# The last four strips of a convolution kernel in an order of their own: second sums also in the mixing banks, pixels in two banks, last band copies in stored rooms, GELU and taps by halves

## The chip, the cores and the metric

One Trainium2 chip, all 8 of its cores, one program on each. Every core computes 4 of the 32 images, and nothing is exchanged between cores. The time is that of the slowest core in device microseconds; lower is better.

## The reference, cut to what matters

x is 32 x 64 x 128 x 128, float32. Two layers, each added to its own input:

```python
x = x + conv3x3(sign(gn(x)), sign(w))          # layer 0, binarized
y = gn(x)                                      # group norm, groups of 2 channels
h = einsum('oc,bchw->bohw', w_in, y)           # 64 -> 256 channels
h = irfft2(rfft2(patches8x8(h)) * fft_params)  # per channel, 8 x 8 patches
h = conv3x3_depthwise(h, w_dw)                 # 256 channels, zero padding
g = gelu(h[:, :128]) * h[:, 128:]
x = x + einsum('oc,bchw->bohw', w_out, g)      # 128 -> 64 channels
```

## The kernel before, in words

A core works in strips of 8 image rows: 16 to an image, N = 64 in all, numbered 0 to 63 (LAST = 63, TAIL = 60). A strip of the 64-channel plane lies on 128 partitions (64 channels, even and odd rows) by 4 x 128 elements. X keeps 32 strips in 16 rooms of two strips each.

The work on a strip n is spread over the steps of one loop, written out for each engine with the same counter t, so that the order of each engine's queue is fixed by hand. In step t:

- Layer 0 of a strip 19 ahead (conv, L629), and the spectrum of strip t + 1 (turn and spectrum, L647 and L656).
- Strip t is mixed from 64 to 256 channels by TensorE in two units (mix, L663), into the two mixing banks of PSUM, mixed_h. ScalarE copies them to SBUF (copy_mixed, L478), and GpSimd multiplies them by the frequency gains (frame, L368) into filtered, a ring of 3 units. The first three strips are framed by VectorE straight from the banks (L821).
- Strip t - 1 is turned back to pixels by TensorE in four parts, two units by two channel halves c (pixels, L678), through one bank called fresh; ScalarE copies each part into plane, a ring of 4 strips (keep_pixels, L485). Two more copies of ScalarE close the ring at its ends (pad_top, pad_bottom).
- The depthwise 3 x 3 taps of strip t - 3. Channel half 0 (later under GELU): SP copies the plane's rows, shifted by 0, 1 and 2 rows, to band (copy_rows, L283; 4 DMAs for each shift, 12 for a strip, a ring of 2), and TensorE adds the taps with diagonal weights in the two banks sums[0] (pe_taps, L688): two of three columns of taps in the loop, all three from strip 60 on. Channel half 1: ScalarE writes the first tap to the two banks sums[1] (seed, L510), VectorE adds seven (L853), ScalarE makes the ninth product in product (multiply, L518), and GpSimd adds it (join, L376) in second.
- Strip t - 4: ScalarE's GELU into gate (L523), GpSimd's product of gate and second (gate_part, L381), TensorE's projection into the bank side (project, L714), ScalarE's copy of it (keep_projection, L539), GpSimd's addition to X (residual, L387), and SP's store to HBM (L328 to L330).

What orders this are semaphores that count strips or operations. kept counts the copies of pixels (4 to a strip), tapped VectorE's taps, started TensorE's taps, framed the framed units, gelu_done, joined, gated and result_done the strips. PSUM has eight banks: sums[0] and sums[1] two each, mixed_h two, fresh and side one each. All work that passes through side takes turns, numbered by bank_uses (L112).

The lines on which the steps around the change rest:

```python
# seed, L514: the second sums of the strip before must have been read
act.wait_ge(tapped, taps_done(n - 1, 1))
# multiply, L519
act.wait_ge(joined, n)
# upper_rows, L294: the band of two strips before must have been used
sp.wait_ge(started, n - BAND_RING + 1)
# start_taps, L702: after the GELU of the strip before has read sums[0]
if n > TAIL: pe.wait_ge(gelu_done, n)
```

In the kernel before, strips 60 to 63 run in the loop as well, with steps up to t = 66 in which ever fewer parts are left. Strip 63 is its own case: its first sums go to the mixing banks (last_taps, L710), its second sums are added by halves of 4 rows, and its join and gate are VectorE's (L902 to L912), by halves; the last projections go to side and fresh (L723).

## Time and profile before

| | |
|---|---|
| median of 3 runs | 971.91 us (971.65 to 972.82) |
| the profiled execution | 972.4 us |
| its slowest core's span, first to last instruction (core 2) | 970.6 us |
| spans of the 8 cores | 968.0 to 970.6 us |
| mean granted TensorE clock | 0.990 to 0.992 |
| busy: TensorE, VectorE, ScalarE, GpSimd | 94%, 87%, 73%, 74% |

All times in the rows further down are microseconds from the start of core 2's span. PE is TensorE's matmul, DVE is VectorE, ACT ScalarE, POOL GpSimd, SPq the queue of SyncE, which only issues DMAs here. A float32 matmul shows as two records. A line number is that of the kernel before.

### The profile page before, as it was taken

What the parts mean: (1) busy time and instruction counts of PE and PEld (TensorE: products, weight loads), DVE (VectorE), ACT (ScalarE), POOL (GpSimd) and SP (SyncE); (2) the same over time, 40 slices, a digit from 0 to 9 for tenths busy, and PEclk for the clock granted to TensorE, in tenths of its full rate; (3) what the DMA queues carried; (4) which work ended last, traced back from release to release, by engine and by line L of the source; (5) the groups of instructions that cost most, each with busy time, mean ns of one, the idle gap of its engine ahead of it and who ended that gap; (6) DMA issues with size and microseconds to landing.
All of it is one profiled execution on the core that took longest, in us unless ns stands there. A gap on an engine that the chain in (4) does not pass through costs nothing.

```text
span 970.6 us, 18335 instructions; the slowest of 8 cores (968.0 to 970.6 us)
## 1 busy us (share of the span) xinstructions
PE 914.1 (94%) x6814; PEld 530.1 (55%) x6814; DVE 846.3 (87%) x753; ACT 704.1 (73%) x1018; POOL 722.7 (74%) x379
## 2 busy tenths in 40 slices
PE   0889999999999999999999999999999999999975
PEld 0246655565565556555555655555556666666531
DVE  0563999998989999999999999999999999999975
ACT  3736778778777887877777777777777777777642
POOL 0002689888888988888888889888888888888852
PEclk9999999999999999999999999999999999999997
DMA  9909568777777878676676667555666666666743
GB/s 199 221 3 192 124 152 188 169 170 166 164 160 170 191 167 179 138 170 149 141 160 149 147 144 166 131 126 130 148 137 149 146 146 152 141 158 135 158 102 85
DMA packets 123836, 146.20 MB, mean 151 GB/s; under 512 B 16532, under 2 KB 99044, under 8 KB 123748
## 3 DMA queue, kind: packets, MB, share of 16 engines
q1 hardware_dynamic: 123748, 145.04, 67.7%
q8 instruction: 54, 0.88, 0.4%
q14 instruction: 34, 0.28, 0.1%
HBM read 25.96 MB, written 16.78 MB: 44 GB/s over the span
## 4 chain that ended last, share of the span: by engine, by line
PE 38%; POOL 34%; issue 13%; SPq 5%; DVE 4%; ACT 3%; DMA 2%; POOLq 0%; ACTq 0%; DVEq 0%
POOL filtered L372 14%; PE fresh L684 10%; PE sums L694 9%; POOL gate L385 8%; POOL second L379 8%; PE mixed_h L674 5%; PE side L719 3%; DVE sums L853 2%; SPq L287 2%; POOL X L389 2%; PE side L659 2%; PE side L641 2%; POOL X L393 2%; PE side L637 2%; SPq L306 2%
## 5 line engine op out<-in xcount | busy, mean ns | idle before, releaser
L853 DVE SCALAR_TENSOR_TENSOR sums<-plane,w_dw_sb,sums 128x1024 f32<-128x1024 f32 (+1 forms) x510 | 631.7, 1273 | 64.7 <-ACT sums L515 55.2
L684 PEld LDWEIGHTS fresh<-sq,filtered 128*128 128x128 f32 x2048 | 248.6, 191 | 103.6 <-ACT plane L493 54.8
L684 PE MATMUL fresh<-sq,filtered 128*128 128x128 f32 x2048 | 295.6, 287 | 8.0 <-ACT plane L493 8.0
L372 POOL TENSOR_TENSOR filtered<-copied_h,gains 128x1024 f32<-128x1024 f32 x122 | 289.3, 2372 | 4.6 <-PE fresh L684 2.9
L694 PE MATMUL sums<-band,diagonals 96*32 96x512 f32 x2064 | 234.5, 595 | 4.7 <-DVE gate L853 2.6
L493 ACT COPY plane<-fresh 128x512 f32<-128x512 f32 x256 | 150.8, 589 | 47.5 <-PE fresh L684 39.8
L389 POOL TENSOR_TENSOR X<-projected,X 128x512 f32<-128x512 f32 x63 | 80.7, 1282 | 132.9 <-ACT projected L542 132.9
L385 POOL TENSOR_TENSOR gate<-second,gate 128x1024 f32<-128x1024 f32 x63 | 149.2, 2369 | 12.6 <-ACT gate L527 3.2
L379 POOL TENSOR_TENSOR second<-product,second 128x1024 f32<-128x1024 f32 x63 | 150.7, 2392 | 0.0
L674 PE MATMUL mixed_h<-w_in_sb,spectra 64*128 64x256 f32 x1024 | 145.2, 402 | 0.9 <-DVE filtered L828 0.9
L482 ACT COPY copied_h<-mixed_h 128x1024 f32<-128x1024 f32 x122 | 122.5, 1004 | 22.6 <-PE mixed_h L674 22.6
L694 PEld LDWEIGHTS sums<-band,diagonals 96*32 96x32 f32 x2064 | 61.0, 109 | 130.0 <-issue 117.5
L674 PEld LDWEIGHTS mixed_h<-w_in_sb,spectra 64*128 64x128 f32 x1024 | 88.1, 186 | 39.3 <-issue 30.0
L520 ACT ACTIVATE product<-plane,w_dw_sb 128x1024 f32<-128x1024 f32 x64 | 73.7, 1151 | 44.9 <-POOL second L379 44.9
L853 DVE SCALAR_TENSOR_TENSOR second<-plane,w_dw_sb,sums 128x1024 f32<-128x1024 f32 (+1 forms) x65 | 81.8, 1260 | 0.1
L393 POOL TENSOR_TENSOR X<-from_side,X 128x512 f32<-128x512 f32 x45 | 58.3, 1294 | 30.1 <-ACT from_side L459 30.1
L515 ACT ACTIVATE sums<-plane,w_dw_sb 128x1024 f32<-128x1024 f32 x64 | 71.3, 1114 | 8.3 <-DVE second L853 7.8
L853 DVE SCALAR_TENSOR_TENSOR gate<-plane,w_dw_sb,sums 128x1024 f32<-128x1024 f32 x60 | 76.5, 1276 | 0.0
L719 PE MATMUL side<-gate,w_out_sb 128*64 128x512 f32 x252 | 68.7, 623 | 1.9
L542 ACT COPY projected<-side 128x512 f32<-128x512 f32 x63 | 36.9, 586 | 46.1 <-PE side L719 46.1
L659 PE MATMUL side<-sq,turned 128*128 128x128 f32 x512 | 67.8, 275 | 0.2 <-ACT stat L439 0.2
L530 ACT ACTIVATE gate<-gate 128x1024 f32<-128x1024 f32 x60 | 63.0, 1051 | 0.0
(82 smaller groups left out, 689.0 us busy)
## 6 DMA issues: line engine op xcount, KB each, us to landing
band<-plane SPq DMA_DIRECT2D x768, 130.0 KB, 2.4
X<-in_x SPq DMA_DIRECT2D x64, 256.0 KB, 5.5
result<-X SPq DMA_DIRECT2D x126, 128.0 KB, 2.5
stat_x<-in_x SPq DMA_DIRECT2D x32, 256.0 KB, 6.0
filtered<-in_w SPq DMA_DIRECT2D x1, 288.0 KB, 6.2
result<-X SPq DMA_DIRECT2D x4, 64.0 KB, 2.1
sq<-in_square SPq DMA_DIRECT2D x2, 64.0 KB, 6.5
w_in_sb<-in_w_in SPq DMA_DIRECT2D x1, 128.0 KB
```

What stands on the lines that cost most here:

```text
L372: nc.gpsimd.tensor_tensor(filtered[:, u % UNITS, :, :], copied_h[:, u % 2, :, :], gains[:, :].unsqueeze(1).broadcast_to([128, 4, 2 * HID]) ...
L379: nc.gpsimd.tensor_tensor(second[:, :, :], product[:, :, :], second[:, :, :], ALU.add).then_inc(joined, 1)
L385: nc.gpsimd.tensor_tensor(g, flat(second[:, :, :]), g, ALU.mult).then_inc(gated, 1)
L389: nc.gpsimd.tensor_tensor(flat(strip_x(n)), projected[:, :], flat(strip_x(n)), ALU.add).then_inc(result_done, 1)
L482: nc.scalar.copy(copied_h[:, u % 2].rearrange("p a b -> p (a b)"), mixed_h[:, :, :, :].rearrange("p a b c -> p (a b c)")).then_inc(copied, 1)
L493: nc.scalar.copy(plane[:, c, top:top + 4, 1:W + 1], fresh[:, :, :]).then_inc(kept, 1)
L659: last = nc.tensor.matmul(side[:, 128 * r:128 * r + 128], turned[:, r, :], to_spectrum, start=True, stop=True)
L674: last = nc.tensor.matmul(mixed_h[:, p, i, :], spectra[64 * p:64 * p + 64, n % 2, 2 * q + i, :], w_in_sb[64 * p:64 * p + 64, :], start=Tru ...
L684: last = nc.tensor.matmul(fresh[:, r, :], filtered[:, u % UNITS, 2 * (r % 2) + r // 2, HID * c:HID * c + HID], to_pixels, start=True, stop ...
L694: last = nc.tensor.matmul(rows[QUAD * g:QUAD * g + QUAD], diagonals[0:3 * QUAD, 4 * dx + g, :], band[0:3 * QUAD, n % BAND_RING, g, 4 * q:4 ...
L719: last = nc.tensor.matmul(side[64 * p:64 * p + 64, :], w_out_sb[:, :], rows[:, :, p, :], start=True, stop=True)
L853: nc.vector.scalar_tensor_tensor(out=goes, in0=window(n, c, tap, row, rows), scalar=w_dw_sb[:, c, tap:tap + 1], in1=there, op0=ALU.mult, o ...
```

## The change

The loops of all engines end one step earlier for strip 63's part (t up to 62), and everything from step 63 on is written out by hand for each engine.

- VectorE takes the second unit of strip 63's framing, straight from the mixing banks (in place of ScalarE's copy and GpSimd's product), after the sixth operation of strip 60. The mixing banks are then free.
- The second sums of strips 61 and 63 go to the mixing banks (second_sums), those of 60 and 62 stay in sums[1]. VectorE's order is a string: strip 60 whole, then 61 and 62 interleaved, then 62 and the two halves of 63 (L and R) interleaved.
- The pixels of strip 63 alternate between side and fresh.
- The band copies of strip 63 go to rooms 0 to 4 of X, once those are stored, and no longer wait for a place in band.
- The first sums of all tail strips are in sums[0]; the taps of 61 to 63 and their GELU run by halves of 4 rows, each half with a semaphore count of its own.
- The ninth product, the second sums' goal and the gate of strip 63 have places of their own, in copied_h and filtered. The join and gate of its upper half are GpSimd's, those of its lower half VectorE's. The last projections go to fresh and then side, and the last store is issued by ScalarE.

The helpers that count VectorE's operations now read one list, OPS. For strips before the tail they give the same counts. At the end of an image SP may copy a strip's lower rows one count of kept earlier (strip_ready).

```diff
+TAIL_ORDER = "0000000" "11111212122" "L2L2R2LRLRLRLRLRR"
+TAIL_STRIPS = {"0": (TAIL, 0, PS), "1": (TAIL + 1, 0, PS), "2": (TAIL + 2, 0, PS), "L": (LAST, 0, 4), "R": (LAST, 4, 4)}
...
+        def second_sums(n):
+            return mixed_sums if n in (TAIL + 1, LAST) else sums[1][:, :, :]
...
             if n % STRIPS == STRIPS - 1:
-                eng.wait_ge(kept, 4 * n + 4)
+                eng.wait_ge(kept, 4 * n + 3 + c)
...
             def upper_rows(n):
                 sp.wait_ge(kept, 4 * n + 3)
                 sp.wait_ge(top_padded, n // RING + 1)
-                if n >= BAND_RING:
+                if n == LAST:
+                    for room in range(5):
+                        sp.wait_ge(stored[room], 128)
+                elif n >= BAND_RING:
                     sp.wait_ge(started, n - BAND_RING + 1)
...
+            lower_rows(LAST - 1)
+            upper_rows(LAST)
+            lower_rows(LAST)
+            store(TAIL)
+            store(TAIL + 1)
+            sp.wait_ge(last_result, 1)
+            last_store(sp, 0)
+            store(TAIL + 2)
...
+            join(TAIL - 1)
+            gate_part(TAIL - 1)
+            frame(LAST, 0)
+            join(TAIL)
+            gate_part(TAIL)
+            residual(TAIL - 1)
+            residual(TAIL)
+            join(TAIL + 1)
+            gate_part(TAIL + 1)
+            join(TAIL + 2)
+            gate_part(TAIL + 2)
+            residual(TAIL + 1)
+            upper = last_second[:, 0:4, :]
+            pool.wait_ge(tapped, taps_done(LAST, 1, 0))
+            pool.wait_ge(last_product_done, 1)
+            nc.gpsimd.tensor_tensor(upper, last_product[:, 0:4, :], upper, ALU.add).then_inc(last_joined, 1)
+            pool.wait_ge(last_joined, 1)
+            pool.wait_ge(tail_gelu, 5)
+            nc.gpsimd.tensor_tensor(last_gate[:, 0:BANK], flat(upper), last_gate[:, 0:BANK],
+                                    ALU.mult).then_inc(last_gated, 1)
+            residual(TAIL + 2)
...
-                act.wait_ge(tapped, taps_done(n - 1, 1))
-                nc.scalar.activation(sums[1][:, :, :], window(n, 1, SEED_TAP, 0, PS), ACT.Copy,
+                if n == TAIL + 1:
+                    act.wait_ge(last_framed, 1)
+                elif n > TAIL + 1:
+                    act.wait_ge(tapped, taps_done(n - 2, 1))
+                else:
+                    act.wait_ge(tapped, taps_done(n - 1, 1))
+                nc.scalar.activation(second_sums(n), window(n, 1, SEED_TAP, 0, PS), ACT.Copy,
...
+            def tail_gelu_part(n, q):
+                act.wait_ge(tail_started, 2 * (n - TAIL - 1) + q + 1)
+                if n < LAST:
+                    act.wait_ge(side_full, USES[n + 3, "P"])
+                goes = (last_gate if n == LAST else gate)[:, BANK * q:BANK * q + BANK]
+                nc.scalar.activation(goes, flat(sums[0][:, 4 * q:4 * q + 4, :]), ACT.Gelu).then_inc(tail_gelu, 1)
...
+            seed(TAIL)
+            gelu(TAIL - 1)
+            copy_mixed(LAST, 0)
+            keep_pixels(LAST - 1, 0, 0)
+            multiply(TAIL)
+            keep_pixels(LAST - 1, 0, 1)
+            seed(TAIL + 1)
+            keep_pixels(LAST - 1, 1, 0)
+            keep_projection(TAIL - 1)
+            keep_pixels(LAST - 1, 1, 1)
+            keep_pixels(LAST, 0, 0, side_rows)
+            gelu(TAIL)
+            keep_pixels(LAST, 0, 1)
+            seed(TAIL + 2)
+            keep_pixels(LAST, 1, 0, side_rows)
+            multiply(TAIL + 1)
+            pad_bottom(LAST)
+            keep_pixels(LAST, 1, 1)
+            keep_projection(TAIL)
+            tail_gelu_part(TAIL + 1, 0)
+            seed(LAST)
+            tail_gelu_part(TAIL + 1, 1)
+            multiply(LAST)
+            multiply(TAIL + 2)
+            keep_projection(TAIL + 1)
+            tail_gelu_part(TAIL + 2, 0)
+            tail_gelu_part(TAIL + 2, 1)
+            tail_gelu_part(LAST, 0)
+            tail_gelu_part(LAST, 1)
+            keep_projection(TAIL + 2)
+            act.wait_ge(last_result, 2)
+            last_store(act, 1)
...
+                if n == TAIL + 1:
+                    pe.wait_ge(gelu_done, TAIL + 1)
+                else:
+                    pe.wait_ge(tail_gelu, 2 * (n - TAIL - 2) + q + 1)
+                pe_taps(n, q, sums[0][:, 4 * q:4 * q + 4, :], 3).then_inc(tail_started, 1)
...
+            mix(LAST, 0)
+            pixels(LAST - 1, 0, 0)
+            start_taps(TAIL)
+            mix(LAST, 1)
+            pixels(LAST - 1, 1, 0)
+            project(TAIL - 1)
+            pixels(LAST - 1, 1, 1)
+            side_bank(USES[N, "P"])
+            pixels(LAST, 0, 0, side_rows)
+            pixels(LAST, 0, 1)
+            pixels(LAST, 1, 0, side_rows)
+            tail_taps(TAIL + 1, 0)
+            pixels(LAST, 1, 1)
+
+            pe.wait_ge(kept, 4 * LAST + 3)
+            project(TAIL)
+            tail_taps(TAIL + 1, 1)
+            tail_taps(TAIL + 2, 0)
+            tail_taps(TAIL + 2, 1)
+            project(TAIL + 1)
+            tail_taps(LAST, 0)
+            tail_taps(LAST, 1)
+            project(TAIL + 2)
+            last_project(0)
+            last_project(1)
...
+            tail = ops_before(TAIL)
+            add_taps(tail, tail + 6)
+            frame(LAST, 1)
+            add_taps(tail + 6, len(OPS))
+            lower = last_second[:, 4:8, :]
+            dve.wait_ge(tapped, len(OPS))
+            dve.wait_ge(last_product_done, 1)
+            nc.vector.tensor_tensor(lower, last_product[:, 4:8, :], lower, ALU.add).then_inc(lower_joined, 1)
+            dve.wait_ge(lower_joined, 1)
+            dve.wait_ge(tail_gelu, 6)
+            g = last_gate[:, BANK:2 * BANK]
+            nc.vector.tensor_tensor(g, flat(lower), g, ALU.mult).then_inc(lower_gated, 1)
```

start_taps of strip 60 now has pixels(LAST - 1, 0, 1) between its two halves.

## Rows read from the trace of the kernel before

**Rows 1.** The page's slices, 24.3 us each, in tenths: TensorE's granted clock

```profile
PEclk9999999999999999999999999999999999999997
```

**Rows 2.** Waits, 905 to 970 us: who waited for whom, us in total, times, longest

```profile
DVE sums L853 <- ACT sums L515: 10.6, 3, 4.1
```

**Rows 3.** Timeline of VectorE: start, us, what, count, idle before it and its releaser

```profile
909.63 1.28 DVE L853 SCALAR_TENSOR_TENSOR second<-plane,w_dw_sb,sums 128x1024 f32<-128x1024 f32 x1
910.82 1.28 DVE L853 SCALAR_TENSOR_TENSOR gate<-plane,w_dw_sb,sums 128x1024 f32<-128x1024 f32 x1
912.17 7.92 DVE L853 SCALAR_TENSOR_TENSOR sums<-plane,w_dw_sb,sums 128x1024 f32<-128x1024 f32 x6
...
925.51 7.92 DVE L853 SCALAR_TENSOR_TENSOR sums<-plane,w_dw_sb,sums 128x1024 f32<-128x1024 f32 x6 [4.11 <-ACT sums L515]
...
950.47 8.00 DVE L853 SCALAR_TENSOR_TENSOR sums<-plane,w_dw_sb,sums 128x512 f32<-128x512 f32 x12 [3.58 <-ACT sums L515]
958.37 1.40 DVE L853 SCALAR_TENSOR_TENSOR second<-plane,w_dw_sb,sums 128x512 f32<-128x512 f32 x2
```

**Rows 4.** Line 828, VectorE's framing in the first steps: ns min/median/max

```profile
L828 DVE TENSOR_TENSOR filtered<-mixed_h,gains x6: 1224/1225/1225, 64.7 to 85.6; 128x1024 f32<-128x1024 f32 x6
```

**Rows 5.** Timeline of TensorE

```profile
912.33 5.36 PE L694 MATMUL sums<-band,diagonals 96*32 96x512 f32 x48
...
920.61 1.13 PE L684 MATMUL fresh<-sq,filtered 128*128 128x128 f32 x8 [0.77 <-ACT plane L493]
...
942.41 5.36 PE L694 MATMUL sums<-band,diagonals 96*32 96x512 f32 x48 [1.14 <-ACT gate L527]
947.70 1.08 PE L719 MATMUL side<-gate,w_out_sb 128*64 128x512 f32 x4
953.32 7.88 PE L694 MATMUL mixed_h<-band,diagonals 96*32 96x512 f32 x48 [4.54 <-DMA band<-plane]
```

**Rows 6.** Timeline of ScalarE

```profile
924.35 1.12 ACT L515 ACTIVATE sums<-plane,w_dw_sb 128x1024 f32<-128x1024 f32 x1
925.40 1.01 ACT L527 ACTIVATE gate<-sums 128x1024 f32<-128x1024 f32 x1
926.31 0.59 ACT L493 COPY plane<-fresh 128x512 f32<-128x512 f32 x1
...
962.74 1.09 ACT L536 ACTIVATE gate<-mixed_h 128x512 f32<-128x512 f32 x2
```

**Rows 7.** Timeline of GpSimd

```profile
926.99 2.36 POOL L379 TENSOR_TENSOR second<-product,second 128x1024 f32<-128x1024 f32 x1
...
962.92 1.26 POOL L389 TENSOR_TENSOR X<-projected,X 128x512 f32<-128x512 f32 x1 [7.35 <-ACT projected L542]
```

**Rows 8.** Timeline of SP's issues, and the chain of waits for one landing

```profile
941.39 6.05 SPq L287 DMA_DIRECT2D band<-plane  x8
948.93 2.48 SPq L287 DMA_DIRECT2D band<-plane  x4
966.13 2.54 SPq L340 DMA_DIRECT2D result<-X  x4
950.82 2.37 DMA band<-plane
```

**Rows 9.** The page's DMA issues: count, KB each, median us to landing

```profile
result<-X SPq DMA_DIRECT2D x126, 128.0 KB, 2.5
result<-X SPq DMA_DIRECT2D x4, 64.0 KB, 2.1
```

**Rows 10.** Line 911, VectorE's two last gates: ns min/median/max

```profile
L911 DVE TENSOR_TENSOR gate<-second,gate x2: 679/982/1285, 963.4 to 964.7; 128x512 f32<-128x512 f32 x2
```

**Rows 11.** Stretches: window, length, busy of PE, PEld, DVE, ACT, POOL, granted clock, DMA

```profile
918.00:925.00 7.00, 5.46 (x39) 3.86 (x36) 3.33 (x3) 3.90 (x6) 4.23 (x4) 1.00 0.38 86
931.00:934.60 3.60, 3.45 (x12) 2.07 (x12) 3.53 (x3) 0.59 (x2) 0.85 (x1) 0.53 0.44 98
953.00:961.50 8.50, 8.18 (x50) 2.25 (x52) 7.98 (x13) 1.15 (x1) 2.42 (x2) 0.68 0.12 26
```

More of the change, by code:

```diff
@@ L319, in _, with store @@
                 load_stat(g)
-            for t in range(N + 3):
+            def store(n):
+                sp.wait_ge(result_done, n + 1)
+                for p in range(2):
+                    sp.dma_start(rows_in(out, p, n, 1), strip_x(n)[64 * p:64 * p + 64]).then_inc(stored[(n // 2) % X_RING], 16)
+            for t in range(N):
                 work = side_work(t)
@@ L326, in _ @@
                 if real(t - 4):
-                    n = t - 4
-                    sp.wait_ge(result_done, n + 1)
-                    for p in range(2):
-                        sp.dma_start(rows_in(out, p, n, 1), strip_x(n)[64 * p:64 * p + 64]).then_inc(stored[(n // 2) % X_RING], 16)
+                    store(t - 4)
                 if t % 2 == 0 and X_RING <= (t + 26) // 2 < GROUPS:
@@ L395, in _ @@
             spread_part(0, USES[-1, "S1"])
-            for t in range(N + 4):
+            for t in range(N - 1):
                 work = side_work(t)
-                if real(t - 4) and t - 4 < LAST:
+                if real(t - 4):
                     join(t - 4)
@@ L492, in keep_pixels @@
                 top = 1 + PS * (n % RING) + 4 * q
-                nc.scalar.copy(plane[:, c, top:top + 4, 1:W + 1], fresh[:, :, :]).then_inc(kept, 1)
+                nc.scalar.copy(plane[:, c, top:top + 4, 1:W + 1], bank).then_inc(kept, 1)
             def pad_top(n):
                 act.wait_ge(kept, 4 * n)
-                act.wait_ge(tapped, OPS_BEFORE[max(n - RING + 1, 0)])
+                act.wait_ge(tapped, ops_before(max(n - RING + 1, 0)))
                 row = plane[:, :, RING * PS, 1:W + 1] if n % STRIPS else zeros[:, :, :].to_broadcast([128, 2, W])
@@ L568, in _ @@
                     seed(t - 3)
-                if real(t - 4) and t - 4 < LAST:
+                if real(t - 4):
                     gelu(t - 4)
@@ L676, in mix, with pixels @@
                 last.then_inc(mixed, 1)
-            def pixels(n, q, c):
+            def pixels(n, q, c, bank=fresh):
                 u = 2 * n + q
-                if c == 0:
+                if c == 0 and u == 2 * LAST + 1:
+                    pe.wait_ge(last_framed, 1)
+                elif c == 0:
                     pe.wait_ge(framed, u + 1)
-                pe.wait_ge(kept, 4 * n + 2 * q + c)
+                pe.wait_ge(kept, 4 * n + 2 * q + c - (1 if n == LAST and q + c else 0))
                 for r in range(4):
-                    last = nc.tensor.matmul(fresh[:, r, :], filtered[:, u % UNITS, 2 * (r % 2) + r // 2, HID * c:HID * c + HID],
+                    last = nc.tensor.matmul(bank[:, r, :], filtered[:, u % UNITS, 2 * (r % 2) + r // 2, HID * c:HID * c + HID],
                                             to_pixels, start=True, stop=True)
@@ L688, in pe_taps @@
             def pe_taps(n, q, rows, columns):
-                if q == 0:
+                copies = last_band if n == LAST else band[:, n % BAND_RING]
+                if q == 0 and n == LAST:
+                    pe.wait_ge(last_band_in, 192)
+                elif q == 0:
                     pe.wait_ge(band_in[n % BAND_RING], 192 * (n // BAND_RING + 1))
@@ L829, in frame, with add_taps @@
                                         gains[:, :].unsqueeze(1).broadcast_to([128, 4, 2 * HID]),
-                                        ALU.mult).then_inc(framed, 1)
-            def add_taps(n, first, last):
-                ops = vector_ops(n) if real(n) else []
-                for i in range(first, min(last, len(ops))):
-                    c, tap, row, rows = ops[i]
-                    own = [j for j in range(i) if ops[j][0] == c and ops[j][2] == row]
+                                        ALU.mult).then_inc(last_framed if n == LAST else framed, 1)
+            def add_taps(first, last):
+                for i in range(first, last):
+                    n, c, tap, row, rows = OPS[i]
+                    own = [j for j in range(i) if OPS[j][:2] == (n, c) and OPS[j][3] == row]
                     if own:
-                        dve.wait_ge(tapped, OPS_BEFORE[n] + own[-1] + 1)
+                        dve.wait_ge(tapped, own[-1] + 1)
                     elif c:
@@ L842, in add_taps @@
                         dve.wait_ge(started, n + 1)
-                    there = sums[c][:, row:row + rows, :]
+                    there = (second_sums(n) if c else sums[0])[:, row:row + rows, :]
                     goes = there
@@ L848, in add_taps @@
                             dve.wait_ge(side_full, USES[n + 3, "P"])
-                    if c and tap == ADDED_TAP - 1:
+                    if c and tap == ADDED_TAP - 1 and n == LAST:
+                        dve.wait_ge(framed, 2 * LAST)
+                        goes = last_second[:, row:row + rows, :]
+                    elif c and tap == ADDED_TAP - 1:
                         if real(n - 1):
@@ L887, in _ @@
             conv_moments(STRIPS + 1)
-            for t in range(N + 4):
+            for t in range(N - 1):
                 work = side_work(t)
```

160 lines of the change are left out of this document (77 added, 83 removed).

## The prediction, made before the changed kernel ran

> **What bounds the kernel now.** I read the slices first: TensorE's granted clock is full in all of them but the last, 946 to 970.6 us, where it is 0.7 [rows 1]. What lies ahead of step 63 is the same code in both kernels (one wait on a strip at a plane's end comes loose by one count), so I leave it at nothing: its order, engines and queues stay. Everything happens after step 63 begins, at about 910 us of 970.6. There the view of waits says that VectorE, which has the longest list, sat idle 10.6 us in three pieces until ScalarE had seeded the second sums [rows 2]; the last taps on TensorE waited 4.54 us for the band copies [rows 5]. The timeline of VectorE shows the pieces: seven operations per strip without a pause, then 4.11 us of nothing, and again 3.58 us before the last strip; its last tap ends at 959.8, and the span 10.8 us later [rows 3]. The reader should see that no engine is full here: each strip goes round ScalarE, VectorE, GpSimd, TensorE one after another, because there is one bank pair for the second sums.
>
> **Prices.** A whole operation of VectorE that depends on the one before costs 1.32 (six in 7.92), an independent one 1.19 (909.63 to 910.82), a half 0.66 (twelve in 8.00) [rows 3]. The framing that goes to VectorE costs 1.22 [rows 4]. On TensorE: three columns of taps 5.36 at full clock, so 2.7 a half; a unit of pixels 1.1 (a mixing the same); a projection 1.1 [rows 5]. ScalarE: a seed 1.1, a GELU 1.0, a copy of pixels 0.6 (0.5 to the next), half a GELU 0.6 [rows 6]. GpSimd: a join 2.36 and a gate, of the same size, as long, a residual or a half 1.3 [rows 7]. SP: an issue 0.64; but eight took 6.05, so that there was 1.0 of pause in them; a copy of the band lands 2.4 after its issue begins [rows 8].
>
> **The change, worked through as a timetable** (us of the profiled execution, each start the latest of its waits, 0.05 to 0.15 for a handover).
>
> VectorE: strip 60's first six operations 912.2 to 920.1. TensorE meanwhile does half of strip 60's taps, a pixel unit that was put between, the other half and the second mixing of strip 63: 912.3 + 2.7 + 1.1 + 2.7 + 1.1 = 919.9. So the moved framing finds its bank full: 920.1 to 921.3, and frees the mixing banks; strip 60's last operation follows to 922.5. This takes 1.0 off ScalarE (a copy) and 2.4 off GpSimd.
> The seed of strip 61 now goes to the mixing banks and only needs that framing: 921.3 to 922.4 instead of 924.35 [rows 6]. VectorE goes on without the 4.1 us gap. But behind this seed on ScalarE are queued the copies of strip 62's pixels, and TensorE waits for them: about 1.1 and 0.8 of idle until 924.9.
> From there the pixels of strip 63 alternate between two banks: TensorE 924.9 to 928.1, the first copy done at 926.6, GELU of strip 60 to 927.6, the seed of strip 62 928.1 to 929.2. VectorE has done five dependent operations of strip 61 by 922.5 + 6.6 = 929.1: the gap is 0.2.
> SP: the gate of strip 60 (927.7 to 930.1) stands ahead of residual 59 on GpSimd (to 931.4), and store 59 stands ahead of sixteen band copies on SP: two stores, four copies of strip 62 (issued 932.7 to 935.2, landed 937.0) and twelve of strip 63, the last issued at 942.2, landed at 944.7. These twelve no longer wait for the taps of strip 61 (five waits on stores long landed, 0.3, take that place).
> TensorE: taps of 61, a pixel unit and projection 60 to 935.5; idle 1.5 for the copies; taps of 62 to 942.4; projection 61; idle 1.3; taps of 63 944.7 to 950.0. The half GELUs let each half of the first sums go as soon as it is read, and no whole GELU stands between two strips (1.14 of idle today) [rows 5].
> VectorE from 929.3: nine whole operations, 10.9, and fourteen halves, 9.2: last tap at 949.5 instead of 959.8. Its lower join, 0.7, to 950.3.
> GpSimd: join 62 942.4, gate 62 945.2 to 947.6, residual 61 to 948.9, upper join to 950.1, upper gate to 951.5, residual 62 to 953.1.
> The end: the GELU of the last half 950.7, lower gate 951.5, the two projections to 952.9, the two sums to 953.3. The lower half's store goes from ScalarE's queue. The trace has no issue there; SP's 0.64 is the nearest, and even 1.3 would stay hidden, since SP ends later: two issues at 952.9, then the two of store 62, the last at 954.8, landing 2.5 later [rows 9], and the 0.5 that today lies between the last landing (968.1 + 2.1) and the span's end [rows 8, 9]: 957.7.
>
> **Three things reach the end within one us of one another** (taps of TensorE 950.0, VectorE 949.5, GpSimd 950.1), so anything late shows up. I add two. First, the joins and gates of the last strip now run on VectorE and GpSimd together, both from SBUF. Today's rows show one gate of VectorE at 1.285 and its twin at 0.68 [rows 10], the long one beside a residual of GpSimd that ended at 964.2 [rows 7]: 0.6 for each meeting. Bounds: nothing, if they miss one another, and 1.2, if both meet; I take 0.6, the one meeting that the row shows. Second, the pauses of SP: at 1.0 in eight issues, sixteen in a row could lose 2.0, and at today's undisturbed four (2.48) none [rows 8]; part of it lies beside TensorE's work, so I take 0.7. The span is then 959.0, 11.6 less. The profiled execution took 972.4, 1.8 above its span, and the median of the runs is 971.9; the difference comes off the median: **960.3 us**.
>
> The Trainium skill (SBUF — State Buffer, section Who interferes with whom) says that a VectorE operation with both inputs in SBUF and a GpSimd operation that reads SBUF exclude one another for their whole length, whichever came first. By that rule the two pairs would line up behind each other, up to 1.3 each; the sum would be 0.3 to 1.3 above the timetable, where I take 0.6. The row of 1.285 agrees: it ends 0.55 after the residual does.
>
> **Rivals.**
> *The clock falls under the last taps.* Today they took 7.88 instead of 5.36 after 4.5 us of idle [rows 5], at a granted 0.68, that is partly at 1.2 GHz [rows 11]; the stretch around 931 was at 0.53 [rows 11]. For it: the timetable leaves idle times of 1.5 and 1.3 ahead of the taps of 62 and 63. Against it: from 918 to 925, busy 5.46 of 7 with pauses of 0.8, TensorE kept full clock [rows 11], and the new idle times are a third of the 4.54. One set of taps so: +2.5, 962.8; both: 965.3. Chance 0.17.
> *The wait comes back one queue further.* From 920.1 to 931.4 there are some ten handovers in a row (framing, seed, copy, pixels, copy, pixels, copy, GELU, gate, residual) before SP may issue; each 0.3 later, or two full pauses of SP, gives +3: 963.3. For it: all three finishing engines hang on it, and seed 62 arrives within 0.2 of its need. Chance 0.15.
> *The copies come no earlier.* If the twelve copies still landed at 953.2 [rows 8], as if the rooms of X were not free, the taps would end at 958.7, and the time be about 969 to 970.5: within 0.2% of no change at its upper end. The rooms 0 to 4 were last stored some twenty strips before. Chance 0.02.
> *Slower: the clock stays low through the tail.* From 925 TensorE has about 25 us of matmuls at full clock. If the pauses at 922 to 925 dropped it to 1.2 GHz and it did not come back, the end would be 25 us later, 985. It turns to a loss when over 12 us of that work runs at half. Today's low stretches are far shorter (3.6 us at 0.53; 8.5 at 0.68) [rows 11]. Chance 0.03.
>
> **Numbers.** Forecast 0.63, and so 960.3. Low end: no meeting, no pause, and a landing or a handover shorter by some tenths: 958.3. High end: with the first two rivals, 965. A measurement of this kernel tells 0.2%, about 2 us, from no change. Faster 0.95, same 0.02, slower 0.03.
>
> **What would show it.** VectorE: no idle over 0.5 between 912 and its last tap at 949 to 951; a framing there at about 920. Seed 61 near 921.3. SP: sixteen copies back to back from about 932.7. The last taps near 944.7, 5.4 long at full clock. A gate of VectorE above 1 us beside GpSimd. It is wrong if the last tap comes after 953, if the taps of 63 start after 948, or if the stretch ahead of 910 changes by over 1 us.

## The result and the profile after

The changed kernel takes **961.87 us** in the median against 972.82 us for the kernel before on the same chip: ratio 0.9896 [0.9884, 0.9908]. The forecast was 960.3, range 958.3 to 965.0: the direction and the range held, the size was 1.6 us too good. The profiled execution took 963.29 us, with spans of 957.6 to 961.2 us; core 6 is the slowest. I read core 3 (959.2 us) as well, as its tail is the usual one.

All of the gain is in the tail, taken here from the start of strip 60's first tap on VectorE to the end of the span, a number that can be worked out for every core: before, 58.1 to 59.0 us on the eight cores; after, 46.95 to 47.7 on seven of them and 49.7 on core 6. The first tap itself starts at 909.9 to 912.7 (912.17 on the slowest core before [rows 3]), so what lies ahead of step 63 did not change, as the prediction had left it.

VectorE on core 3, changed kernel, in the form of [rows 3]:

```profile
911.60 7.92 DVE L988 SCALAR_TENSOR_TENSOR sums<-plane,w_dw_sb,sums 128x1024 f32<-128x1024 f32 x6
919.42 1.22 DVE L961 TENSOR_TENSOR filtered<-mixed_h,gains 128x1024 f32<-128x1024 f32 x1
...
921.91 6.59 DVE L988 SCALAR_TENSOR_TENSOR mixed_h<-plane,w_dw_sb,mixed_h 128x1024 f32<-128x1024 f32 x5
928.71 1.29 DVE L988 SCALAR_TENSOR_TENSOR sums<-plane,w_dw_sb,sums 128x1024 f32<-128x1024 f32 x1 [0.22 <-ACT sums L584]
...
948.26 0.75 DVE L988 SCALAR_TENSOR_TENSOR copied_h<-plane,w_dw_sb,mixed_h 128x512 f32<-128x512 f32 x1
949.04 1.46 DVE L1045 TENSOR_TENSOR copied_h<-copied_h 128x512 f32<-128x512 f32 x1
951.92 1.59 DVE L1049 TENSOR_TENSOR filtered<-copied_h,filtered 128x512 f32<-128x512 f32 x1 [1.42 <-ACT filtered L610]
```

Ahead of the last tap no idle time over 0.22 is left of the 4.11 and 3.58 of before. The list ends at 949.0, and then something new shows: a join of 1.46 and a gate of 1.59, both of a half strip, for which a gate without company took 0.68 [rows 10].

TensorE on core 3, against [rows 5]:

```profile
922.44 1.16 PE L791 MATMUL fresh<-sq,filtered 128*128 128x128 f32 x8 [1.12 <-ACT plane L557]
924.37 1.13 PE L791 MATMUL side<-sq,filtered 128*128 128x128 f32 x8 [0.77 <-ACT plane L557]
...
936.55 7.05 PE L804 MATMUL sums<-band,diagonals 96*32 96x512 f32 x48 [1.63 <-DMA band<-plane]
943.53 1.08 PE L831 MATMUL side<-gate,w_out_sb 128*64 128x512 f32 x4
945.80 5.36 PE L804 MATMUL sums<-X,diagonals 96*32 96x512 f32 x48 [1.19 <-ACT gate L610]
```

The idle times are those of the forecast (1.1, 0.8, 1.5, 1.3), but the taps of strip 62 took 7.05 where full clock gives 5.36. On core 6 it was the other set:

```profile
925.76 1.92 PE L791 MATMUL fresh<-sq,filtered 128*128 128x128 f32 x8
...
937.05 5.36 PE L804 MATMUL sums<-band,diagonals 96*32 96x512 f32 x48 [0.65 <-DMA band<-plane]
945.80 8.45 PE L804 MATMUL sums<-X,diagonals 96*32 96x512 f32 x48 [2.39 <-DMA X<-plane]
```

Windows (columns as in [rows 11]), first core 3, then core 6:

```profile
924.00:936.00 12.00, 10.55 (x84) 5.35 (x84) 11.64 (x11) 8.99 (x14) 6.98 (x5) 1.00 0.63 146
937.60:941.00 3.40, 3.40 (x23) 1.08 (x16) 3.40 (x5) 0.12 (x1) 1.46 (x1) 0.50 0.77 174
```

```profile
924.80:928.20 3.40, 3.40 (x18) 3.40 (x18) 3.33 (x3) 2.00 (x3) 0.60 (x1) 0.50 0.63 146
945.30:952.10 6.80, 6.30 (x32) 1.79 (x36) 5.14 (x8) 0.60 (x1) 4.79 (x4) 0.50 0.34 77
```

A granted 0.50 is the 1.2 GHz level. Every core has such a stretch. On cores 0, 2, 3, 4 and 7 it lies under the taps of strip 62 (7.05 each); on cores 1, 5 and 6 it lies at 924.6, under the pixels, and core 6 has a second one under the taps of strip 63. The last is why core 6 ends last. Cores 1 and 5, whose taps all ran at full clock, have the shortest tails (46.95 and 47.2).

ScalarE's seeds of strips 61 and 62 on core 3, then SP and GpSimd:

```profile
920.75 1.12 ACT L584 ACTIVATE mixed_h<-plane,w_dw_sb 128x1024 f32<-128x1024 f32 x1 [4.04 <-DVE filtered L961]
927.56 1.12 ACT L584 ACTIVATE sums<-plane,w_dw_sb 128x1024 f32<-128x1024 f32 x1
```

```profile
930.78 1.34 SPq L358 DMA_DIRECT2D result<-X  x2
932.22 2.43 SPq L320 DMA_DIRECT2D band<-plane  x4
934.90 8.14 SPq L318 DMA_DIRECT2D X<-plane  x12
943.08 8.13 SPq L358 DMA_DIRECT2D result<-X  x4
954.17 1.23 SPq L301 DMA_DIRECT2D result<-X  x2
955.45 1.25 SPq L358 DMA_DIRECT2D result<-X  x2
```

```profile
927.12 2.38 POOL L428 TENSOR_TENSOR gate<-second,gate 128x1024 f32<-128x1024 f32 x1 [2.86 <-ACT gate L600]
929.47 1.29 POOL L432 TENSOR_TENSOR X<-projected,X 128x512 f32<-128x512 f32 x1
...
949.91 1.71 POOL L470 TENSOR_TENSOR copied_h<-copied_h 128x512 f32<-128x512 f32 x1
952.92 1.73 POOL L432 TENSOR_TENSOR X<-projected,X 128x512 f32<-128x512 f32 x1
```

The order is the forecast one: gate of strip 60, residual 59, and, as soon as that residual ends at 930.76, store 59 and the sixteen copies behind it. The two slow half operations of GpSimd (1.71, 1.73 for some 1.3) lie beside the join and the gate of VectorE above.

### The profile page after: what moved, and what is told of

It is laid out like the page before. It is cut to its first block, busy times and chain, and to the rows that moved or that the text cites. A ratio compares the mean times of both kernels' runs of the same rounds, so it can differ in the third digit from the quotient of the medians.

```text
span 961.2 us, 18338 instructions; the slowest of 8 cores (957.6 to 961.2 us)
## 1 busy us (share of the span) xinstructions
PE 914.0 (95%) x6814; PEld 530.3 (55%) x6814; DVE 844.9 (88%) x752; ACT 703.2 (73%) x1019; POOL 722.9 (75%) x380
## 4 chain that ended last, share of the span: by engine, by line
PE 82%; DVE 6%; ACT 3%; SPq 3%; issue 2%; DMA 1%; POOL 1%; POOLq 0%; ACTq 0%; DVEq 0%
PE fresh L791 24%; PE sums L804 22%; PE mixed_h L778 13%; PE side L831 6%; PE side L763 5%; DVE sums L988 4%; PE side L757 3%; PE side L745 3%; PE side L741 3%; SPq L341 2%; PE sums L745 2%; PE sums L741 2%; ACT plane L557 1%; SPq L318 1%; DMA X<-in_x 1%
## 5 line engine op out<-in xcount | busy, mean ns | idle before, releaser
L988 DVE SCALAR_TENSOR_TENSOR sums<-plane,w_dw_sb,sums 128x1024 f32<-128x1024 f32 x492 | 615.9, 1285 | 54.1 <-ACT sums L584 44.9
L557 ACT COPY plane<-fresh 128x512 f32<-128x512 f32 x254 | 149.6, 589 | 45.1 <-PE fresh L791 37.6
L988 DVE SCALAR_TENSOR_TENSOR second<-plane,w_dw_sb,sums 128x1024 f32<-128x1024 f32 x62 | 79.1, 1275 | 0.0
L584 ACT ACTIVATE sums<-plane,w_dw_sb 128x1024 f32<-128x1024 f32 x62 | 69.1, 1114 | 8.3 <-DVE second L988 7.8
```

The costliest lines, as they stand in the source:

```text
L557: nc.scalar.copy(plane[:, c, top:top + 4, 1:W + 1], bank).then_inc(kept, 1)
L988: nc.vector.scalar_tensor_tensor(out=goes, in0=window(n, c, tap, row, rows), scalar=w_dw_sb[:, c, tap:tap + 1], in1=there, op0=ALU.mult, o ...
```

## The experiments

Each is an edit of the changed kernel, and all compute the whole reference. Three numbers are given: the median, its ratio to the kernel before on the same chip with the 95% interval, and the tails of the eight cores in the profiled execution. The medians of the kernel before were 972.4 to 972.6 in these jobs. Two medians that differ by 1 us have intervals that overlap (they reach 1.2 to 2.1 us to either side); for such differences I rely on the eight tails, which repeat within 0.1 us where the clock is the same.

**One bank pair again, and the strips one after another.**

```diff
-TAIL_ORDER = "0000000" "11111212122" "L2L2R2LRLRLRLRLRR"
+TAIL_ORDER = "0000000" "1111111" "2222222" "LRLRLRLRLRLRLR"
         def second_sums(n):
-            return mixed_sums if n in (TAIL + 1, LAST) else sums[1][:, :, :]
+            return sums[1][:, :, :]
```

(and each seed waits for the last tap of the strip before it; strip 63's follows strip 62's ninth product)

> Second sums of all strips in the one pair of banks, strips in order. If the second bank pair is what took VectorE's idle time away (my theory), VectorE must again wait for each seed: a seed (1.1) and its handover before strips 61 and 62, and before strip 63 a wait until strip 62's last tap is through. VectorE's last tap 3 to 5 us later, the time 3 to 5 us above the changed kernel's 961.9 (965 to 967). Rival: the gain came from the copies of the last strip, the halves and the pixels; then the time stays within 1 us of 961.9.

Measured: 966.77 us, 0.9939 [0.9924, 0.9954], tails 51.7 to 53.7. The second pair, with the order that goes with it, is worth 4.9 us, the upper end of what I expected. VectorE on core 3:

```profile
923.89 7.92 DVE L983 SCALAR_TENSOR_TENSOR sums<-plane,w_dw_sb,sums 128x1024 f32<-128x1024 f32 x6 [1.27 <-ACT sums L579]
932.77 1.28 DVE L983 SCALAR_TENSOR_TENSOR second<-plane,w_dw_sb,sums 128x1024 f32<-128x1024 f32 x1 [0.97 <-POOL gate L428]
935.32 7.92 DVE L983 SCALAR_TENSOR_TENSOR sums<-plane,w_dw_sb,sums 128x1024 f32<-128x1024 f32 x6 [1.27 <-ACT sums L579]
```

The gap for each seed is back, at 1.27, three times, and the last taps of strips 61 and 62 wait 0.97 and 1.21 for GpSimd's gate: 6.0 us of idle in all. It is VectorE's list that makes the time here, not the clock under the last taps: the two longest tails (53.7 and 53.6, cores 4 and 6) are those whose last taps ran at full clock.

ScalarE is free to seed at once here, while before the change it was not (4.11): there the seed, at 924.35 [rows 6], stood behind copies that waited for TensorE, the last of them

```profile
923.87 0.59 ACT L493 COPY plane<-fresh 128x512 f32<-128x512 f32 x1 [0.49 <-PE fresh L684]
```

So of the gap of 4.11 the single pair explains about a third; the rest was the queue of ScalarE ahead of the seed, which the order written out by hand takes away.

**The interleaving alone.** The first two lines of the diff above, and nothing else.

> Both bank pairs, but VectorE's order strip by strip, 60, 61, 62 and then the halves. If the banks do the work and the interleaving is of little use, VectorE's last tap comes 0 to 1.5 us later (more operations that depend on the one before, 1.32 instead of 1.19), and the time moves by under 1 us from 961.9, as the taps of 63 on TensorE end last. If the interleaving carries the gain, VectorE stalls at the seed of 62 or the gate of 60, and the time is 3 us or more higher.

Measured: 962.36 us, 0.9894 [0.9877, 0.991], tails 47.7 to 49.5. No difference that can be told: with two bank pairs the strips may as well follow one another. On core 0 strip 62's six taps follow strip 61 without a pause.

**The last copies back in the band ring.**

```diff
                 if n == LAST:
-                    for room in range(5):
-                        sp.wait_ge(stored[room], 128)
+                    sp.wait_ge(tail_started, 2)
```

(they go to strip 63's place in band, and TensorE reads them there)

> The last strip's copies go back to the ring, and wait for the taps of strip 61 (both halves, which end at about 935). In the changed kernel these copies were issued from 934.9 on, behind store 59 and the copies of 62 on SP. If SP's order is what sets them (my theory), the rooms in X are worth nothing: the time within 1 us of 961.9. If the early copies of the last strip carry the gain, the taps of 63 come some us later and the time is 3 us or more higher.

Measured: 963.99 us, 0.9914 [0.9899, 0.9929], 2.1 above the changed kernel where I expected 1 at most. Five cores have the tails of the changed kernel, 46.9 to 47.7. Cores 5, 6 and 7 have 49.8 to 50.4. On them the clock fell under the pixels, the taps of strip 61 ended 24.8 us into the tail, and the first copy of strip 63 was issued 0.1 after them; with the rooms of X it had come at 24.2 on core 5. Core 1 waited in the same way, but its twelve issues had less pause in them (7.6 us against 8.2 to 8.9), and it lost nothing. Core 5, SP and TensorE:

```profile
933.07 12.46 SPq L318 DMA_DIRECT2D band<-plane  x16
```

```profile
947.45 7.92 PE L799 MATMUL sums<-band,diagonals 96*32 96x512 f32 x48 [3.65 <-DMA band<-plane]
```

After 3.65 us of idle the last taps ran in part at 1.2 GHz: 7.92. So the place in the ring costs nothing where the taps of strip 61 end before the copies are free to go, and some 3 us, the clock's share in it, on three of the four cores where they end later.

**All of strip 63's pixels in one bank.**

```diff
-            pixels(LAST, 0, 0, side_rows)
+            pixels(LAST, 0, 0)
             pixels(LAST, 0, 1)
-            pixels(LAST, 1, 0, side_rows)
+            pixels(LAST, 1, 0)
```

(each unit waits for the copy of the one before it)

> The pixels of strip 63 go through one bank again, each part after the copy of the one before. TensorE should wait 0.8 us at a copy, two or three times, and for a GELU once: the last pixels 2 us later. But TensorE then waited 1.6 us for the copies of strip 62 in any case, and those do not hang on it. So the time within 1 us of 961.9 by my theory; 2 to 3 us higher if the pixels of 63 lie on the path.

Measured: 965.06 us, 0.9921 [0.9906, 0.9936], 3.2 above the changed kernel where I expected 1 at most. Again the cores fall apart. Cores 1, 3 and 7 have a tail of 46.2, **shorter** than any core of the changed kernel: their taps of strip 62, in one block with the second half of strip 61's (7.93 for 72 records), and those of strip 63 (5.36) ran at full clock. Cores 0, 2, 5 and 6 have 47.6 to 48.1, with 7.05 under the last taps. On core 3 the pause ahead of the last taps was longer than any of the changed kernel's on that core, and the clock stayed full:

```profile
943.28 5.36 PE L804 MATMUL sums<-X,diagonals 96*32 96x512 f32 x48 [2.18 <-DMA X<-plane]
```

Core 4 has 50.2. Its TensorE and the window:

```profile
926.14 2.08 PE L791 MATMUL fresh<-sq,filtered 128*128 128x128 f32 x8 [0.68 <-ACT plane L557]
928.99 2.04 PE L791 MATMUL fresh<-sq,filtered 128*128 128x128 f32 x8 [0.77 <-ACT plane L557]
930.96 4.57 PE L804 MATMUL sums<-band,diagonals 96*32 96x512 f32 x24
```

```profile
924.40:934.60 10.20, 8.76 (x42) 5.32 (x44) 8.11 (x7) 5.14 (x7) 3.58 (x2) 0.50 0.58 132
```

10.2 us at 1.2 GHz: a unit of pixels takes 2.0 for 1.13, the half of strip 61's taps 4.57 for 2.78, and VectorE stands idle 4.8 us ahead of its last tap. Where the clock holds, the second bank is worth nothing, as three cores show; in the time, that of the slowest of eight cores, it is worth 3.2. Why the low stretch can be this long without it is not shown; that the bank keeps TensorE's pauses short there (0.7 to 0.8 at each unit without it, none with it) is the likeliest reason.

**Store 59 behind the copies.** In the changed kernel the copies stand behind store 59, this behind residual 59, and this behind the gate of strip 60.

```diff
-                if real(t - 4):
+                if real(t - 4) and t < LAST:
                     store(t - 4)
...
             lower_rows(LAST)
+            store(TAIL - 1)
             store(TAIL)
```

> SP issues store 59 after all sixteen copies instead of ahead of them. If that store, which waits for a residual behind a gate, is what holds the copies (my theory), the copies of 62 start at about 15 us after strip 60's first tap instead of 20.6, those of 63 end 5 us earlier, the 1.6 us of idle ahead of the taps of 62 goes, and with it the stretch of low clock under them: tails of 45 to 46 us on the cores instead of 47 to 50, the time 2 to 4 us below 961.9, near 959. Rival: VectorE and GpSimd end last anyway; then the time stays within 1 us.

Measured: 960.66 us, 0.9878 [0.9861, 0.9894], tails 45.8 to 46.6: 1.2 us less, where I expected 2 to 4. The two medians alone would not tell it from nothing, but the longest tail is shorter than the changed kernel's shortest (46.95). On core 3:

```profile
922.05 8.34 SPq L320 DMA_DIRECT2D band<-plane  x12
930.64 7.58 SPq L318 DMA_DIRECT2D X<-plane  x12
938.27 11.55 SPq L358 DMA_DIRECT2D result<-X  x6
```

```profile
933.24 7.93 PE L805 MATMUL sums<-band,diagonals 96*32 96x512 f32 x72
```

The four copies of strip 62 no longer wait; the taps of strips 61 (second half) and 62 run as one block of 72 records at full clock. No core has a low stretch under its taps. The gain is small as VectorE's list (last tap 37.4 us into the tail, as in the changed kernel) now ends last, followed by a join of 0.69 and a gate of 1.63.

**Residual 59 ahead of the gate of strip 60 on GpSimd**, with the store left where it was. This is the other way to free the copies.

```diff
             join(TAIL)
-            gate_part(TAIL)
             residual(TAIL - 1)
+            gate_part(TAIL)
```

> The same wait taken away at its other end: GpSimd does residual 59 in the 3 us in which it waits for strip 60's GELU, ahead of that gate, and SP keeps its order. By my theory the store is issued at about 14 us after strip 60's first tap and the copies follow at once: the same gain as with the store moved, less up to 1 us for the two issues of the store that still stand ahead of the copies (959 to 960). If moving the store gains and this does not, it was something else than the wait for the residual, such as the pile of twenty issues in a row.

Measured: 960.52 us, 0.9875 [0.986, 0.989], tails 45.5 to 46.7, with the issue of store 59 on core 3 at 15.9 us into the tail instead of 19.2. Two edits on two queues, that share only the wait which they take out, give the same gain: the wait for residual 59 is what held the copies.

On cores 0, 1 and 6 the clock fell under the last taps, and it cost nothing: with 45.5 us they have the shortest tails of this run, as VectorE's list ends last here. Core 0:

```profile
943.21 7.05 PE L804 MATMUL sums<-X,diagonals 96*32 96x512 f32 x48 [1.94 <-DMA X<-plane]
```

**The moved framing back on ScalarE and GpSimd.**

```diff
+            frame(LAST, 1)                     # GpSimd
             join(TAIL)
...
+            copy_mixed(LAST, 1)                # ScalarE
             seed(TAIL + 1)
...
-            frame(LAST, 1)                     # VectorE
```

> The framing of the last unit goes back to ScalarE's copy and GpSimd's product. By the rows after, GpSimd idled 2.0 us before join 60 and 2.9 us before gate 60, so its 2.4 us are covered; VectorE gets 1.2 us back, of which the seed of 61 (then at about 20.2 instead of 20.75) gives 0.5. I expect the time within 1 us of 961.9, rather 0.5 below. If the framing on VectorE is what frees the mixing banks in time, strip 61 starts later and the time is 1 us or more higher.

Measured: 961.05 us, 0.9884 [0.9869, 0.9899], tails 47.3 to 47.5: 0.8 less in the median, within its interval. VectorE gets 1.2 of its list back and 0.7 of idle in exchange ahead of strip 61's taps, as it waits for the seed that a copy now precedes on ScalarE. The framing didn't have to move.

**VectorE's last two operations with one operand in PSUM.** The order of the fifth experiment, and the lower half of strip 63's second sums stays in the mixing banks instead of moving to copied_h with the last tap.

```diff
-                    if c and tap == ADDED_TAP - 1 and n == LAST:
+                    if c and tap == ADDED_TAP - 1 and n == LAST and row:
+                        pass
+                    elif c and tap == ADDED_TAP - 1 and n == LAST:
...
-            lower = last_second[:, 4:8, :]
+            lower = mixed_sums[:, 4:8, :]
```

> The store moved as in e5, and VectorE keeps the lower half of the last second sums in the mixing bank, so that its join and gate read one operand each from SBUF and one from PSUM. If VectorE and GpSimd shut each other out where both read two operands from SBUF, the lower gate falls from 1.63 to about 0.68, GpSimd's upper gate from 1.7 to 1.27 and its last residual from 1.75 to 1.27, and the tails are 0.5 to 1.0 us below those of e5 (45.8 to 46.7). If the long operations come from something else (the place in filtered, the start of the GELU), they stay long and the tails as they are.

Measured: 959.77 us, 0.9868 [0.9853, 0.9882], tails 45.1 to 46.1. Core 0, VectorE's lower gate, then GpSimd:

```profile
949.52 0.69 DVE L1052 TENSOR_TENSOR filtered<-mixed_h,filtered 128x512 f32<-128x512 f32 x1
```

```profile
948.91 1.26 POOL L474 TENSOR_TENSOR filtered<-copied_h,filtered 128x512 f32<-128x512 f32 x1
950.14 1.29 POOL L433 TENSOR_TENSOR X<-projected,X 128x512 f32<-128x512 f32 x1
```

and the same three operations on core 3 with the order alone:

```profile
950.47 1.63 DVE L1050 TENSOR_TENSOR filtered<-copied_h,filtered 128x512 f32<-128x512 f32 x1
```

```profile
949.86 1.69 POOL L474 TENSOR_TENSOR filtered<-copied_h,filtered 128x512 f32<-128x512 f32 x1
951.52 1.74 POOL L433 TENSOR_TENSOR X<-projected,X 128x512 f32<-128x512 f32 x1
```

VectorE's gate falls from 1.63 to 0.69, GpSimd's gate from 1.69 to 1.26 and its residual from 1.74 to 1.29, with the operations still side by side; so it is on all eight cores of both runs. By the Trainium skill (SBUF — State Buffer, section Who interferes with whom) a VectorE operation with both inputs in SBUF and a GpSimd operation that reads SBUF keep each other out. The trace agrees, and shows that the recorded length of an operation holds what it waits for the other one.

**No halves.** The taps of strips 61 to 63 wait for both halves of the GELU before them, and each half of a GELU for both halves of the taps.

```diff
-                act.wait_ge(tail_started, 2 * (n - TAIL - 1) + q + 1)
+                act.wait_ge(tail_started, 2 * (n - TAIL - 1) + 2)
...
-                    pe.wait_ge(tail_gelu, 2 * (n - TAIL - 2) + q + 1)
+                    pe.wait_ge(tail_gelu, 2 * (n - TAIL - 2) + 2)
```

> The changed kernel with the halves tied together: a half of the taps waits for both halves of the GELU, and each half of the GELU for both halves of the taps. By the rows after, the taps of 62 wait for their copies in any case; the taps of 63 follow the GELU of 62 and should come 0.5 us later, and the upper GELU of 63 2.7 us later, so that GpSimd's upper gate starts after 42 instead of 40. I expect tails 1 to 1.5 us longer and the time 1 to 1.5 above 961.9. If the halves carried a large part of the gain, 3 us or more.

Measured: 965.67 us, 0.9927 [0.9912, 0.9942], tails 48.9 to 52.2: 3.8 instead of 1 to 1.5. TensorE on core 7:

```profile
938.79 8.60 PE L804 MATMUL sums<-band,diagonals 96*32 96x512 f32 x48 [2.24 <-ACT gate L610]
950.07 5.36 PE L804 MATMUL sums<-X,diagonals 96*32 96x512 f32 x48 [1.67 <-ACT gate L610]
```

Cores 1 and 2, with 7.05 for strip 62 and 5.36 for strip 63 like most cores of the changed kernel, have tails of 49.0 and 48.9, 1.3 to 1.4 longer: that is the price of the waits, and what I had expected in all, though I had taken no part of it for the taps of strip 62, which begin 0.6 later. The rest is the clock, 8.41 to 8.66 for strip 62 on five cores and a second set at 7.05 on core 4.

**All that had helped, in two versions.** Both have the store behind the copies, residual 59 ahead of the gate, the lower half in PSUM, and store 62 ahead of the last store on SP. Version a keeps the framing on VectorE and puts a copy of pixels ahead of strip 61's seed on ScalarE; version b has the framing on GpSimd and leaves the rest of ScalarE's order.

```diff
             store(TAIL + 1)
+            store(TAIL + 2)
             sp.wait_ge(last_result, 1)
             last_store(sp, 0)
-            store(TAIL + 2)
```

> Store 59 after the copies, residual 59 ahead of the gate, the lower sums left in the bank, ScalarE's copy of strip 62's pixels ahead of the seed of 61, and store 62 ahead of the last strip's. By my theory the path is then VectorE's own list: last tap at 37.4 us after strip 60's first, join and gate 1.4, projection 0.6, sum 0.4, and SP's four issues and a landing: tails of 44.5 to 45.3 us, with no core over 46 as no pixel unit waits for a copy behind a seed; the time 959.2 to 959.8. If the low clock still hits a core at the pixels, one tail stays at 46.5 and the time at 960.5.

> As e10, but ScalarE's order left as it is and the framing back on GpSimd. VectorE's last tap at 37.0 where the clock holds, 0.4 earlier than in e10, but up to 38.2 where the clock is low under the pixels, since TensorE keeps its two pauses there. Tails of 44.2 to 45.5; the time 958.8 to 960.2, which I cannot tell from e10 beforehand.

Measured: a 958.45 us, 0.9856 [0.9842, 0.9871], tails 44.4 to 44.9; b **958.02 us**, 0.9855 [0.9839, 0.9872], tails 44.3 to 44.6. The two can't be told apart. Both are some 0.8 below the low end of what I expected (959.2 and 958.8). On core 3 of version b:

```profile
931.66 7.93 PE L805 MATMUL sums<-band,diagonals 96*32 96x512 f32 x72
941.79 5.36 PE L805 MATMUL sums<-X,diagonals 96*32 96x512 f32 x48 [1.19 <-ACT gate L612]
```

The taps of strips 62 and 63 ran at full clock on all eight cores, and the eight tails lie within 0.36 us of one another; in the changed kernel they are spread over 2.8.

**Version b with the last copies in the ring**, the third experiment's edit.

> e11 with the last strip's copies back in the ring, as in e3. In e11 they were issued from 19.1 us after strip 60's first tap; the taps of strip 61, for which they must now wait, end at 22.8. By my theory the rooms of X are worth little in the changed kernel only because the store held SP longer than the ring would have; here the twelve issues (8.2) and the landing (2.4) bring the taps of 63 to 33 instead of 30.3, after 3 to 4 us of idle, so that the low clock takes some cores as well: tails of 45.5 on the cores that it spares, 47 to 48 on those that it takes, the time 1.5 to 3.5 us above e11's 958.0. If the rooms are of no use in any order, the time stays within 0.5 of 958.0.

Measured: 961.51 us, 0.9888 [0.9867, 0.991], tails 47.1 to 48.9: 3.5 us more, the upper end of what I expected, as no core was spared the low clock. TensorE on core 7:

```profile
942.97 8.72 PE L800 MATMUL sums<-band,diagonals 96*32 96x512 f32 x48 [3.20 <-DMA band<-plane]
```

The last taps start 32.3 us into the tail instead of 30.3, and then run at 7.05 on six cores, 8.48 and 8.72 on two. The rooms of X, worth 2.1 us in the changed kernel, where store 59 held the copies, are worth 3.5 once it doesn't. The difference between these two is about the size of the intervals; that on five of eight cores the rooms were worth nothing with the store, and on all eight something without, is not.

## Why the prediction held, and where it missed

The timetable against core 3 of the changed kernel, in us from strip 60's first tap (worked out from the rows above, or from the same views):

| | forecast | measured |
|---|---|---|
| framing on VectorE | 7.9 | 7.82 |
| seed of strip 61 | 9.1 | 9.15 |
| seed of strip 62 | 15.9 | 15.96 |
| first copy of strip 62 issued | 20.5 | 20.6 |
| last copy issued | 30.0, 30.7 with the pauses | 30.87 |
| taps of strip 62 start | 24.8 | 24.95 |
| taps of strip 63 start | 32.5 | 34.20 |
| VectorE's last tap ends | 37.3 | 37.41 |
| last sums end | 41.1 | 43.18 |
| span ends | 45.5, 46.8 with both additions | 47.65 |

- **The mechanism** held: the second bank pair lets VectorE run through (taking it away costs 4.9), and the seed of strip 61 comes at the framing. Seven of the ten entries, down to VectorE's last tap, lie within 0.2 us.
- **The seam of SP** held too: store 59 behind residual 59, then sixteen copies with pauses of 0.7 or so. I read it as a price of the change; it was one that could be avoided, which the two edits on SP and GpSimd show.
- **The copies' new place**: the forecast that they don't wait for the taps is right. The rival by which they come no earlier (0.02) didn't happen. What the place alone is worth hangs on the store, 2.1 us with it and 3.5 without, as far as these two can be told apart.
- **The step that missed is the rival on the clock.** I gave it 0.17 and priced one set of taps at +2.5. The clock fell on all cores, once at least, and under a set of taps on six of them; the price of a set was 1.7 on the five cores on which the taps of strip 62 took 7.05, and 3.1 on core 6 with 8.45. My argument against it was that pauses of 0.8 had left the clock full before [rows 11]. In the changed kernel TensorE was at full clock and busy 10.55 of 12 us on core 3, with no pause over 1.63, ahead of the stretch at 0.50.
- **The meetings of VectorE and GpSimd** were mis-sized: I took one, 0.6. There were two, the join (1.46 for 0.69, so 0.8) and the gate (1.59 for 0.69, so 0.9). By the Trainium skill's rule (SBUF — State Buffer, Who interferes with whom) up to 1.3 was to be added above the timetable for the two pairs, by an estimate; the rows give 1.7.
- These two don't add up to 1.6 by themselves, as they overlap. The taps of strip 63 begin 1.7 late, GELU and gate come late with them, and the gate is 0.9 longer: the last sums end 2.05 after the timetable, of which 1.3 was allowed for. So the usual tail is 0.8 longer than forecast. The rest, also 0.8, lies around the span: in the median run the slowest core's span is 959.8, which the usual tail gives too (912.17 + 47.65), and the time is 2.1 above it, where I had allowed 1.3. Where that comes from is open.
- **In part the size is luck.** On core 3 the taps of strip 63 waited 1.19 us for the GELU behind the slow taps of strip 62, and not for the copies. At full clock they would have waited for the copies, until about 33.3 (an estimate: last issue 30.87, and 2.4 to its landing). So of the clock's 1.7, which the sum had left out, only 0.9 reached the last taps; the rest hid behind the pauses of SP, for which 0.7 was in the sum.
- **The wait one queue further** (0.15) did not come: the ten handovers took what they were given (residual 59 ends 19.2 us into the tail on core 3, as forecast).
- **Slower with a low clock throughout** (0.03) did not come; the longest low stretch in an experiment that lay under work on the path, 10.2 us on core 4 of the one with a single pixel bank, cost that core 4 us.

Three of my expectations for experiments missed for the same reason as the prediction. I had priced the ring, the single pixel bank and the missing halves by their timetable alone (0 to 1.5 us), and each cost 1 to 2.5 us more, on those cores on which the clock fell. The expectation for store 59 missed on the other side: I had not looked at what would end last once the copies were gone, VectorE's own list and the meeting behind it.

What stays open: why a given core's clock falls under the pixels and another's under the taps, with the same instructions and pauses. The runs show that it first happens in the changed kernel after idle times of 0.8 to 1.7 us. With store or residual 59 moved, where the taps of strips 61 and 62 are one block, it doesn't happen under that block; it did happen under the taps of strip 63 on three cores when the residual was moved, and on four with a single pixel bank. The length of the pause doesn't decide it: with the single pixel bank it stayed full after 2.18 us ahead of the last taps of core 3, and fell after 2.15 on core 5. The runs don't show what does.

## What to carry to other kernels

- Look at what shares a queue with the transfer that is needed soon. A store that waits for a result is harmless in a steady loop, and in a tail it holds up every copy behind it. Here a swap of two lines on either of two queues was worth 1.2 to 1.4 us, and the interleaved order and the moved framing nothing that could be told.
- In a tail in which TensorE ends last, cost a pause of TensorE twice: its length, and 1.7 to 3 us of taps at the lower clock on the slowest core. Where another engine's list ends last, the low clock can cost nothing (the three cores above with residual 59 moved). A part that is free by the timetable can still be the one that keeps the pauses short, so test it again after each other repair, as with the rooms of X.
- Where VectorE and GpSimd finish side by side, leave one operand of VectorE's operations in PSUM, if it comes from there anyway.

## What the runs showed of the hardware

- TensorE's clock went to 1.2 GHz on all eight cores of the changed kernel after pauses no longer than 1.7 us (on core 3 at 10.55 busy of 12; only core 6's second low stretch followed a longer one, of 2.39). In the kernel with a single pixel bank a low stretch went on for 10.2 us while TensorE was busy 8.76 of them.
- When the operations meet, both engines' records grow: VectorE's 0.69 to 1.46 and 1.63, GpSimd's 1.27 to between 1.69 and 1.74. With one operand of VectorE's in PSUM neither does.
- An issue on ScalarE's queue takes a little longer than one on SP's, 1.41 for two against 1.23 to 1.34. It starts at 954.81 on core 3, and lies beside SP's issues, as forecast:

```profile
954.81 1.41 ACTq L301 DMA_DIRECT2D result<-X  x2
```
